# Table loads, identity products and product order at sublayer heads of a twelve-sublayer decoder

## What was changed

It raises four tails by three identity products each (behind the LoRA experts, the third layer's cross attention, the fourth layer's attention and its cross attention), and adds four identity products between the routing weights' products and the down products in the third layer's experts. ScalarE's table load ahead of the power attention, and the first weight rounding and table load ahead of the LoRA experts, move into programs that run before `x` is complete. The first projection of the rotary cross attention and of the sink attention waits for the features of the first sequence alone. In the sink attention, the output products of the unit before now stand ahead of a unit's value products; three identity products of the last unit go, and five others come one unit later.

```diff
-TAIL = {0: 0, 1: 5, 2: 7, 3: 0, 4: 7, 5: 7, 6: 7, 7: 7, 8: 7, 9: 7, 10: 5}
+TAIL = {0: 0, 1: 5, 2: 7, 3: 0, 4: 7, 5: 10, 6: 7, 7: 10, 8: 7, 9: 10, 10: 8}
@@ experts_2, tensor
                              start=True, stop=True).then_inc(chosen, 1)
+        keep_clock(core, 4, 6, 0)
         for p in range(PAIRS):
@@ power_attention
+    @block.scalar_ahead
+    def _(act):
+        nc.scalar.preload_act_table_set(LN_EXP_SET)
+
     @block.scalar
...
         round_qk(0)
-        nc.scalar.preload_act_table_set(LN_EXP_SET)
         context_features(core, None, act, ctx_turned, ctxT_done, core.bank[7:8])
@@ rotary_cross_attention, tensor
-                if n == 4:
-                    pe.wait_ge(s["features_done"], B)
+                if n in (4, 5):
+                    pe.wait_ge(s["features_done"], n - 3)
@@ sink_attention, tensor
         n_tensor(pe)
-        pe.wait_ge(s["features_done"], B)
+        pe.wait_ge(s["features_done"], 1)
         pe.wait_ge(core.weights_loaded["L2a"], 16)
         project_all([j for j, at in enumerate(PROJECT_AT) if at < 0])
+        pe.wait_ge(s["features_done"], B)
...
-                if u == 1:
+                if u == 2:
                     keep_clock(core, 5, 7, D)
...
+            if inside(step, OUT_AT):
+                u = step - OUT_AT
+                i, a = u // 4, u % 4
+                pe.wait_ge(oT_done, u + 1)
+                for m in range(4):
+                    last = nc.tensor.matmul((y_bank, x_bank)[i][:, 0:D], oT[:, u % 2, m * P:(m + 1) * P], wo[:, 4 * a + m, :],
+                                            start=(a == 0 and m == 0), stop=(a == 3 and m == 3))
+                if a == 3:
+                    last.then_inc(y_made, 1)
             if inside(step, TURN_AT):
                 u = step - TURN_AT
                 i, a = u // 4, u % 4
-                if u == NU - 1:
-                    keep_clock(core, 3, 0, 0)
                 if u:
                     pe.wait_ge(oT_done, u)
...
                 last.then_inc(o_made, 1)
             project_all(here[1:])
-            if inside(step, OUT_AT):
...
@@ lora_experts
+    @block.scalar_ahead
+    def _(act):
+        act.wait_ge(core.weights_loaded["L1f"], 16)
+        round_chunk(act, 0)
+        nc.scalar.activation(exact(ah), w["a_in"], ACT.Copy).then_inc(ah_done, 1)
+        nc.scalar.preload_act_table_set(SIGMOID_SET)
+
     @block.scalar
     def _(act):
...
-        act.wait_ge(core.weights_loaded["L1f"], 16)
-        round_chunk(0)
-        nc.scalar.activation(exact(ah), w["a_in"], ACT.Copy).then_inc(ah_done, 1)
-        nc.scalar.preload_act_table_set(SIGMOID_SET)
         n_scalar(act)
```

More of the change, by code:

```diff
@@ L2576, in _, with round_chunk @@
         last.then_inc(y_made, 1)
+    def round_chunk(act, c):
+        if c >= SLOTS:
+            act.wait_ge(chunk_down, c - SLOTS + 1)
+        nc.scalar.activation(exact(wh[:, c % SLOTS, :]), chunk_w[:, c, :], ACT.Copy).then_inc(wh_done, 1)
+    @block.scalar_ahead
[4 more added lines that the diff above has]
+        nc.scalar.preload_act_table_set(SIGMOID_SET)
     @block.scalar
     def _(act):
[L2580 to L2583, removed]
-        act.wait_ge(core.weights_loaded["L1f"], 16)
-        round_chunk(0)
-        nc.scalar.activation(exact(ah), w["a_in"], ACT.Copy).then_inc(ah_done, 1)
-        nc.scalar.preload_act_table_set(SIGMOID_SET)
         n_scalar(act)
@@ L2592, in _ @@
         for c in range(1, SLOTS):
-            round_chunk(c)
+            round_chunk(act, c)
         nc.scalar.preload_act_table_set(SILU_SET)
@@ L2607, in _ @@
             if c >= 2 and c + 2 < CH:
-                round_chunk(c + 2)
+                round_chunk(act, c + 2)
     @block.vector
```

## The computation

```python
x = x + _L0_attn_ref(_layernorm(x)); x = x + _L0_xattn_ref(_layernorm(x), ctx, mask); x = x + _L0_ffn_ref(_layernorm(x))
x = x + _L1_attn_ref(_layernorm(x))        # power attention, 16 query heads, gated
x = x + _L1_xattn_ref(_layernorm(x), ctx)  # rotary cross attention
x = x + _L1_ffn_ref(_layernorm(x))         # routed LoRA experts, below
x = x + _L2_attn_ref(_layernorm(x))        # sink attention, below
x = x + _L2_xattn_ref(_layernorm(x), ctx, memory_mask)
x = x + _L2_ffn_ref(_layernorm(x))         # third layer's experts, below
x = x + _L3_attn_ref(_layernorm(x)); x = x + _L3_xattn_ref(_layernorm(x), ctx, ctx); x = x + _L3_ffn_ref(_layernorm(x))

# _L1_ffn_ref: scores = sigmoid(x @ W_router); top 2 of 8, normalised to w
gate = x @ W_gate + lora(x, sA_gate, sB_gate) + expert_lora(x, A_gate, B_gate, w)
up = x @ W_up + lora(x, sA_up, sB_up) + expert_lora(x, A_up, B_up, w)
hidden = silu(gate) * up
out = hidden @ W_down + lora(hidden, sA_down, sB_down) + expert_lora(hidden, A_down, B_down, w)

# _L2_attn_ref: 32 query heads on 8 key heads of 64
q, k, v = x @ Wq + bq, x @ Wk + bk, x @ Wv + bv           # rotary embedding on q and k
probs = softmax(concat([q @ k.T, sinks]))[..., :-1]
out = (probs @ v) @ Wo + bo

# _L2_ffn_ref: one of 8 experts of rank 64
prob = softmax(x @ Wg.T); gate = argmax(prob)
y = einsum('ner,eor->no', (x @ A.T) * one_hot(gate), Bw) * 4.0 * prob[gate]
```

## The kernel as it stood

| | before |
|---|---|
| time, median of 3 | 575.44 us |
| the profiled execution's own time | 574.58 us |
| its span, slowest core (5) | 572.8 us |
| spans of the 8 cores | 568.2 to 572.8 us |
| mean granted TensorE clock of the cores | 0.974 to 0.987 |
| TensorE busy | 526.0 us (92%) |
| VectorE busy | 368.0 us (64%) |
| ScalarE busy | 326.9 us (57%) |
| GpSimd busy | 250.7 us (44%) |

### One profiled run, no edit

One profiled execution on the slowest core, in us unless ns is written; L12 is line 12 of the kernel. 1 busy time (PEld: TensorE's weight loads), 2 busy tenths in 40 slices (PEclk: granted clock), 3 DMA queues, 4 the chain that ended last, 5 costly groups with the idle time before them and its releaser, 6 DMA issues. The chain is left out here.

```text
span 572.8 us, 10566 instructions; the slowest of 8 cores (568.2 to 572.8 us)
## 1 busy us (share of the span) xinstructions
PE 526.0 (92%) x3762; PEld 442.5 (77%) x3762; DVE 368.0 (64%) x1013; ACT 326.9 (57%) x721; POOL 250.7 (44%) x224
## 2 busy tenths in 40 slices
PE   5899997799899889999989999989899898889997
PEld 5899995465699879996457998974456577789997
DVE  4567766899655546667786442457988646465554
ACT  7767755899575455543466765531344432276663
POOL 2555542111367354430786433423334303148873
PEclk9989999899998999999999999999999998989999
DMA  8991006700191390000600003913000049900000
GB/s 227 327 334 41 2 1 180 281 1 2 58 331 65 113 329 9 3 1 32 227 1 2 1 1 115 312 63 127 2 0 1 1 144 303 345 0 2 1 1 20
DMA packets 4355, 57.33 MB, mean 100 GB/s; under 512 B 592, under 2 KB 976, under 8 KB 2128
## 3 DMA queue, kind: packets, MB, share of 16 engines
q1 hardware_dynamic: 4304, 56.66, 29.7%
HBM read 56.40 MB, written 0.26 MB: 99 GB/s over the span
## 5 line engine op out<-in xcount | busy, mean ns | idle before, releaser
L1159 POOL TENSOR_TENSOR exact_parts<-arena,exact_parts 128x768 fp32r<-128x768 f32 x39 | 72.0, 1850 | 30.5 <-ACT exact_parts L1177 14.9
L240 POOL TENSOR_TENSOR norm_small<-norm_small 128x1 f32<-128x1 f32 x24 | 13.9, 583 | 86.6 <-DVE norm_small L233 86.6
L1211 PE MATMUL bank<-exact_parts 128*128 128x256 f32 x156 | 42.4, 292 | 0.0
L1212 PE MATMUL bank<-exact_parts 128*128 128x256 f32 x156 | 42.1, 291 | 0.0
L220 PE MATMUL bank<-const_sb 128*128 128x128 f32 x230 | 31.3, 282 | 4.3 <-DMA const_sb<-in_const 4.3
L220 PEld LDWEIGHTS bank<-const_sb 128*128 128x128 f32 x230 | 29.5, 196 | 6.3 <-DMA const_sb<-in_const 4.3
L1177 ACT ACTIVATE exact_parts<-arena 128x768 fp32r<-128x768 f32 x39 | 32.5, 839 | 0.0
L1217 PE MATMUL bank<-exact_parts 128*128 128x256 f32 x156 | 32.1, 291 | 0.0
L1212 PEld LDWEIGHTS bank<-exact_parts 128*128 128x128 f32 x156 | 31.3, 201 | 0.0
L1211 PEld LDWEIGHTS bank<-exact_parts 128*128 128x128 f32 x156 | 31.3, 200 | 0.0
L455 PE MATMUL bank<-exact_parts 128*128 128x256 f32 x96 | 27.2, 303 | 3.3 <-ACT exact_parts L569 1.9
(11 more groups left out here) (405 smaller groups left out, 1806.1 us busy)
## 6 DMA issues: line engine op xcount, KB each, us to landing
arena<-in_w_L3f SPq DMA_DIRECT2D x1, 9616.0 KB, 37.4
arena<-in_w_L0a SPq DMA_DIRECT2D x7, 1280.0 KB, 21.4
arena<-in_w_L2a SPq DMA_DIRECT2D x1, 6800.0 KB, 24.2
arena<-in_w_L1a SPq DMA_DIRECT2D x1, 6280.0 KB, 21.9
arena<-in_w_L1x SPq DMA_DIRECT2D x1, 6272.0 KB, 22.5
arena<-in_w_L0f SPq DMA_DIRECT2D x1, 6088.0 KB, 23.6
arena<-in_w_L1f SPq DMA_DIRECT2D x1, 3608.0 KB, 14.2
arena<-in_w_L3sel SPq DMA_DIRECT2D x1, 1408.0 KB, 8.0
```

The lines of the kernel that those rows point to most:

```text
L1159: nc.gpsimd.tensor_tensor(exact(wl[:, i % LOW_SLOTS, :]), chunk_w[:, order[i], :], wh[:, i % SLOTS, :], ALU.subtract).then_inc(wl_done, 1)
L1211: nc.tensor.matmul(banks[n], high[:, n * KD + k, :], xh[:, k, :], start=(k == 0), stop=False)
L1212: nc.tensor.matmul(banks[n], high[:, n * KD + k, :], xl[:, k, :], start=False, stop=False)
```

## Measured

Run time went down by 1.2%.

| | before | after |
|---|---|---|
| time, median of 10 runs each | 575.78 us | 569.02 us |
| ratio, 95% interval | | 0.9878 [0.9858, 0.9898] |
| the profiled execution's own time | 574.58 us | 568.83 us |
| spans of the 8 cores | 568.2 to 572.8 us | 562.6 to 567.0 us |
| mean granted clock of the cores | 0.974 to 0.987 | 0.981 to 0.993 |

The account below looks back on a forecast made before the run. The prediction took the kernel as one chain of twelve sublayers, bound by TensorE (busy 92%): its waits, lower clock and queue order. Terms 0.7 + 0.6 + 2.0 + 0.1 + 1.5 = 4.9 us gave 570.5 us, range 567.8 to 573.5.

Parts of the forecast that it names:

- early table, power attention: Head of the power attention: ScalarE's 1.28 us table load moves into idle time before the sublayer, transposes then bound; 0.7 us.
- early table, LoRA experts: Head of the LoRA experts: ScalarE's 1.28 us table load moves into idle time before the sublayer, transposes then bound; 0.6 us.
- order in the sink attention: Last two units: half the 3.72 us output block moves into TensorE's wait for copies; with earlier gaps, 2.0 us.
- half-sequence starts: First projections of rotary cross attention and sink attention wait for the first sequence's features alone; about 0.1 us.
- clock: Four sublayer heads fall to 1.2 GHz after thin TensorE stretches, 6.0 us in all; added identity products give back 1.5 us.
- half block: End of the sink attention: half the 3.72 us output products moves into TensorE's wait for the copies; 1.9 us.
- Extra work was free: Added identity products cost nothing if they fit: three take 0.7 us, in idle stretches of about 0.9 us.
- The way to the other side: Low stretches stay, one or two more follow (1.5 us each), longer tails delay transposes 0.7 us at four heads: 577 us.

## Looking back

### Why the prediction was right in time and sign, and where its sum was off

The prediction gave 570.5 us (567.8 to 573.5); the kernel took 569.02 us, 0.9878 of the time before [0.9858, 0.9898], or 7.0 us less where 4.9 were forecast. The gain has two main causes, and the times do not rank them. One is the order in the sink attention: with the output products moved ahead of the value products alone, the two sublayers that hold this loop took 85.34 us instead of 88.20 on cores whose clock did not fall, and the kernel took 0.9957 of its time [0.9931, 0.9983] (2.5 us less). The other is the early table loads of ScalarE ahead of the power attention and of the LoRA experts: alone they gave 0.9944 [0.9926, 0.9961] (3.2 us less), 1.23 us by removed waits and most of the rest by the clock.

Term by term, from the time between sublayer starts in the traces:

| term | forecast | measured |
|---|---|---|
| early table, power attention | 0.7 us | 0.55 us (73.65 to 73.10) |
| early table, LoRA experts | 0.6 us | 0.68 us (37.35 to 36.67) |
| order in the sink attention | 2.0 us | 2.86 us (88.20 to 85.34, order alone) |
| half-sequence starts | 0.1 us | 0.28 us in the sink attention (85.34 to 85.06), 0 in the rotary cross attention (77.37 before and after) |
| clock | 1.5 us | 1.65 us on the mean core |
| sum | 4.9 us | 6.0 us on the mean core |

The 0.28 us are not from the five identity products that moved: with them put back, cores that did not fall took the same 67.1 us.

**The tables.** The step was that a load of 1.28 us sat between the transposes and the copies that feed TensorE, and that the transposes would bound them then. It held: after, the copies wait 0.54 and 1.11 us for the transposes, and TensorE's waits of 0.52 and 0.44 us for the copies are gone. In the power attention the copies did not start right behind the load: a copy of the context features of 0.60 us came between.

The Trainium skill, "ScalarE: Activation LUTs", section "What ACT_TABLE_LOAD costs", puts a switch of tables at about 2.66 us, of which 1283 ns are the load and the rest a drain. The trace of the kernel before agrees on the load, 1.28 us, but shows nothing of the rest at this place: the load at 195.33 us was followed by the next activation at 196.62 us, 0.01 us behind its end. The measurement decides.

**The order: the term that was mis-sized.** The prediction looked at the end, where a block of 3.72 us followed the last value product. It counted 1.9 us for half of that block and 0.1 us for all earlier gaps, 2.0 us in all; 2.86 us were measured, and nearly all of them came from the earlier gaps. Following one instruction through the traces of core 5, before and after, shows where the changed kernel's lead grows. These are TensorE's score groups, before:

```profile
409.53 1.16 PE L2265 MATMUL bank<-arena 64*128 64x128 f32 x16 [2.42 <-DVE arena L2407]
...
425.22 1.16 PE L2265 MATMUL bank<-arena 64*128 64x128 f32 x16
...
439.63 1.16 PE L2265 MATMUL bank<-arena 64*128 64x128 f32 x16
...
446.00 1.16 PE L2265 MATMUL bank<-arena 64*128 64x128 f32 x16
```

and after:

```profile
407.90 1.16 PE L2270 MATMUL bank<-arena 64*128 64x128 f32 x16 [1.30 <-DVE arena L2410]
...
423.18 1.16 PE L2270 MATMUL bank<-arena 64*128 64x128 f32 x16
...
437.20 1.16 PE L2270 MATMUL bank<-arena 64*128 64x128 f32 x16
...
442.97 1.16 PE L2270 MATMUL bank<-arena 64*128 64x128 f32 x16
```

The lead is 1.63, 2.04, 2.43 and 3.03 us, and 4.50 us at the end of the last output product (464.29 and 459.79 us). The turns of the loop before the last units gave 1.40 us, the last units 1.47 us.

Of the 1.40 us, 0.60 came in the turn in which the value product had waited 0.82 us for the copies of the transposed probabilities, with the ready output products behind it. The four full turns before gave 0.80 us together. One of them had held a wait of 0.33 us for VectorE and gave 0.40. Two gave 0.2 each, by shorter steps: what follows the eight output products started 1.82 us behind their start instead of 1.92, and what follows the four transposes of the rotated queries 0.44 instead of 0.53. Why these are shorter in the new order is not shown.

The last units did not gain where the prediction had it. These are GpSimd's last scaling of the probabilities (L2228), TensorE's transposes in the last two turns (L2279) and the identity products behind them (L220), before:

```profile
450.55 1.90 POOL L2228 TENSOR_TENSOR arena<-arena 128x1024 f32<-128x1024 f32 x1 [4.48 <-DVE arena L2420]
452.59 1.06 PE L2279 MATMUL bank<-const_sb,arena 128*128 128x128 f32 x8
...
457.75 1.04 PE L2279 MATMUL bank<-const_sb,arena 128*128 128x128 f32 x8
458.63 0.83 PE L220 MATMUL bank<-const_sb 128*128 128x128 f32 x6
```

and the transposes after:

```profile
449.55 1.06 PE L2284 MATMUL bank<-const_sb,arena 128*128 128x128 f32 x8 [1.66 <-POOL arena L2232]
...
453.28 1.09 PE L2284 MATMUL bank<-const_sb,arena 128*128 128x128 f32 x8
```

Up to the transposes at 452.59 and 449.55 us the lead hardly moves (3.03 to 3.04 us): in both kernels TensorE started them 0.14 or 0.15 us behind GpSimd's end, so the output products that filled a wait of 1.25 us there only made room for a wait of 1.66 us. From these transposes to the next (457.75 and 453.28 us) the lead grows by 1.43 us, as the other wait of 1.25 us is filled and nothing else takes its place. From there to the end it grows by 0.03 us: the output products of 1.89 us went into a wait that was only 0.76 us long (458.63 to 459.39 us, with identity products in it), the value product came 1.1 us later behind the transposes than before, and the copy of its result now holds back the last output product by 0.69 us. All eight cores show the same three steps within 0.03 us, and so does the kernel with the new order alone. So the half block, counted at 1.9 us, gave 0.03.

**The clock: right in size, wrong in source.** The step was that three more identity products behind four sublayers would keep TensorE at 2.4 GHz, and that four stretches of 4 us at a lower clock, priced at 6.0 us in all, would give back 1.5. That price was too high: on the same core the four falls cost 0.72, 0.66, 0.61 and 0.71 us against cores that did not fall, 2.7 us in all, and all falls in the nine sublayers had cost the mean core 2.0 us. It lost 1.65 us less to half clock after the change, so the count of 1.5 us came out near by luck, and not by the products: with the products alone the kernel took 0.9990 [0.9969, 1.0011]. The products work at one head, the fourth layer's experts: 0 of 24 cores fell there in the three profiled kernels with the longer tail, 17 of 40 in the five without, at 0.7 us each; this gave 0.5 of the 1.65 us. At the third layer's experts they did nothing that shows: 8 of 24 fell with them and 12 of 40 without. Most of the clock's gain, 0.9 of 1.65 us, came in power attention and the LoRA experts, whose tails did not change, from the early tables, which take away TensorE's wait for the copies at the head. The sink attention gave 0.15 us. With late tables 17 of 24 cores fell in power attention, with early ones 13 of 32 and none for twice as long; in the LoRA experts 9 of 24 and 0 of 32. That activity at the head is what counts was shown by putting identity products in those waits, and in one of 0.75 us for VectorE ahead of the power attention's transposes, with the tables left late: no core fell in either sublayer, and the kernel took 0.9975 [0.9959, 0.9991]. Over 20 us around the power attention's head on one core, the granted clock was 0.83 without the fill and 1.00 with it.

The Trainium skill, "TensorE: Matmul & The Clock Gate", Part 1, says that "the default state is throttled, and activity releases the throttle". The filled heads agree, with no fall on eight cores in the power attention, where three kernels without the fill fell on 17 of 24.

**Extra work was free.** The prediction held that 0.7 us of products fits in idle stretches of 0.9 us. It did: the fourth layer's attention and cross attention took 11.42 and 8.14 us before and after.

**The way to the other side**, new stretches at half clock and transposes held up by the longer tails, did not occur. (Its 577 us do not come out of its own terms either: 575.44 us, less 3.4 of gains, with two stretches at 1.5 and four delays at 0.7, are 577.8 us.) There were fewer low stretches in the sink attention, on 0 cores instead of 6, and no transposes came late: behind the four longer tails TensorE still waited 0.39, 0.24, 0.21 and 0.25 us (core 5) for the normed activations.

What stays open: why the changed kernel's clock did not fall in the sink attention, where it had fallen on 18 of 32 cores with the five identity products at the second unit; with them put back there one core of eight fell. The remaining 1 us between 6.0 us on the mean core and 7.0 us in the time lies inside the interval, and the time follows the slowest core, which changes with where the clock falls.

### What to carry to other kernels

In a queue that runs in order, put work whose inputs are one step old ahead of the instruction that waits for fresh ones. Size it over every turn of the loop, not only at its end: here the turns before the last units gave 1.40 of 2.87 us. And before a wait is counted, ask what comes next on the path: one wait of 1.25 us gave nothing, because the next instruction waited for GpSimd, and one gave 1.43. Look at what an engine does between the arrival of data and its first use, and move table loads and roundings that need no new data ahead of it. Filler products are worth only what the clock records of all cores say at that head: count the cores that fall, since one core may fall or not by chance. And price a fall by what cores with and without it took, not by its length.

### What the runs showed of the hardware

The same program falls to half clock on some cores and not on others in one execution: in the kernel before, power attention took 73.65 us on three cores, 74.4 to 74.7 on two and 75.4 to 75.9 on three. What a fall costs depends on what bounds the stretch: 0.7 to 1.1 us in power attention, 0.7 us in the LoRA experts and the last experts, 0.6 us in the third layer's experts, and in the sink attention 0.2 us before, but 0.6 us with the new order alone (67.40 to 67.98 us). The traces show why the last two differ. Before, cores that fell were 0.5 to 0.6 us late at the next score group and got 0.2 to 0.4 us of it back in the turn in which a core that did not fall waited 0.33 us for VectorE; with the new order that wait is gone, and they stay 0.5 to 0.6 us late to the end.
